# Attention over eight positions: score matmuls in four column groups, and weights spread to channels from three bf16 parts

### Which function is being tuned?

```python
qkv = x @ in_proj_weight.T + in_proj_bias
q, k, v = jnp.split(qkv, 3, axis=-1)            # each to (t, b, h, d), t = 8, b = 512, h = 16, d = 16
p = (pos @ pos_proj_weight.T + pos_proj_bias).reshape(-1, h, d)
ac = jnp.einsum('tbhd,sbhd->bhts', q + r_w_bias, k)
bd = _rel_shift(jnp.einsum('tbhd,rhd->bhtr', q + r_r_bias, p))[..., :t]
attn = jax.nn.softmax((ac + bd) * scale, axis=-1)
ctx = jnp.einsum('bhts,sbhd->tbhd', attn, v).reshape(t, b, e)
return ctx @ out_proj_weight.T + out_proj_bias
```

### Which lines change?

Scores: the 32 rows of two neighbouring keys form one of four groups; a score matmul has 32 output columns and writes to the 32 PSUM rows of its group, and `pair` orders the products so that neighbouring ones fall into different groups. TensorE does them four at a time in the odd steps. Weights: after the softmax, ScalarE and VectorE split each weight into three bf16 parts (hi, mid, lo), by three copies and two subtractions; the parts of one group are turned back by one set of four bf16 matmuls, so that 3 x 32 rows hold them, and `weigh` becomes one bf16 matmul of 96 rows per chunk. There are four turns back and four copies to `w_row` per query instead of one each, in steps 4 to 7; VectorE's `share` moves from step 3 to step 2. The position sums inside the products stay as they are.

```diff
+    GROUPS = 4
+    PARTS = 3
+    TWO = T // GROUPS
+    ROW = TWO * NH
+    def pair(i):
+        r, c, j = i // (HC * GROUPS), i // GROUPS % HC, i % GROUPS
+        return TWO * j + r, c, j, slice(ROW * j, ROW * (j + 1))
...
-    heads = sb("heads", [P, PAIRS, P])
-    unheads = sb("unheads", [P, PAIRS, P])
+    heads = sb("heads", [P, TWO, HC, ROW])
+    unheads_f = sb("unheads_f", [PARTS * ROW, TWO, HC, P])
+    unheads = sb("unheads", [PARTS * ROW, TWO, HC, P], BF16)
+    identb = sb("identb_a", [P, P], BF16)
...
-    w_row = sb("w_row", [P, S])
+    split = sb("split", [P, 4, GROUPS, PARTS, ROW], BF16)
+    rest = sb("rest", [P, 4, P])
+    w_row = sb("w_row", [PARTS * ROW, GROUPS, S], BF16)
...
+                    s, c, j, rows = pair(i)
                     pe.wait_ge(score_vector.sem, score_vector.at(t, f"prod{i}"))
-                    mm(ps[:, 0, :], heads[:, i, :], prod[:, i % AHEAD, :], i == 0, i == PAIRS - 1).then_inc(score_tensor.sem, 1)
+                    mm(ps[rows, 0, :], heads[:, s % TWO, c, :], prod[:, i % AHEAD, :], i < GROUPS, i >= PAIRS - GROUPS)\
+                        .then_inc(score_tensor.sem, 1)
...
-            def turn_back(t):
-                pe.wait_ge(soft_vector.sem, soft_vector.at(t, "w"))
+            def turn_back(t, j):
+                if j:
+                    pe.wait_ge(soft_scalar.sem, soft_scalar.at(t, f"w{j - 1}"))
+                else:
+                    pe.wait_ge(soft_scalar.sem, soft_scalar.at(t, "lo"))
                 for n in range(4):
-                    last = nc.tensor.transpose(ps[:, 1, n * P:(n + 1) * P], s_tok[:, n, :], ident[:])
+                    last = mm(ps[0:PARTS * ROW, 1, n * P:(n + 1) * P], split[:, n, j, :, :].rearrange("p q r -> p (q r)"), identb[:],
+                              True, True)
                 last.then_inc(soft_tensor.sem, 1)
             def weigh(t, s):
-                if s == 0:
-                    pe.wait_ge(soft_scalar.sem, soft_scalar.at(t, "w"))
+                if s % TWO == 0:
+                    pe.wait_ge(soft_scalar.sem, soft_scalar.at(t, f"w{s // TWO}"))
...
-                    last = mm(ps[:, 2 + 2 * (s % 2) + c, :], unheads[:, s * HC + c, :], w_row[:], True, True)
+                    last = mm(ps[:, 2 + 2 * (s % 2) + c, :], unheads[:, s % TWO, c, :], w_row[:, s // TWO, :], True, True)
...
-                    if scored is not None:
-                        score(scored, range(s * HC, (s + 1) * HC))
+                    if scored is not None and s % 2:
+                        score(scored, range((s - 1) * HC, (s + 1) * HC))
                     if softened is not None and s == 0:
                         turn(softened)
-                    if softened is not None and s == 5:
-                        turn_back(softened)
+                    if softened is not None and s >= 4:
+                        turn_back(softened, s - 4)
...
                 nc.scalar.activation(s_tok[:], s_tok[:], ACT.Exp).then_inc(soft_scalar.sem, 1)
-                act.wait_ge(soft_tensor.sem, soft_tensor.at(t, "back"))
-                if not isinstance(t, int) or t:
-                    act.wait_ge(mix_tensor.sem, mix_tensor.at(t - 1, f"w{T - 1}"))
-                nc.scalar.activation(w_row[:], ps[:, 1, :], ACT.Copy).then_inc(soft_scalar.sem, 1)
+                parts = split[:].rearrange("p n j q r -> p n q j r")
+                left = rest[:].rearrange("p n (j r) -> p n j r", j=GROUPS)
+                act.wait_ge(soft_vector.sem, soft_vector.at(t, "w"))
+                nc.scalar.activation(parts[:, :, 0], s_tok[:].rearrange("p n (j r) -> p n j r", j=GROUPS), ACT.Copy).then_inc(soft_scalar.sem, 1)
+                act.wait_ge(soft_vector.sem, soft_vector.at(t, "rest1"))
+                nc.scalar.activation(parts[:, :, 1], left, ACT.Copy).then_inc(soft_scalar.sem, 1)
+                act.wait_ge(soft_vector.sem, soft_vector.at(t, "rest2"))
+                nc.scalar.activation(parts[:, :, 2], left, ACT.Copy).then_inc(soft_scalar.sem, 1)
+                for j in range(GROUPS):
+                    act.wait_ge(soft_tensor.sem, soft_tensor.at(t, f"back{j}"))
+                    if not isinstance(t, int) or t:
+                        act.wait_ge(mix_tensor.sem, mix_tensor.at(t - 1, f"w{TWO * j + TWO - 1}"))
+                    nc.scalar.activation(w_row[:, j, :], ps[0:PARTS * ROW, 1, :], ACT.Copy).then_inc(soft_scalar.sem, 1)
...
+            V.tensor_copy(identb[:], ident[:]).then_inc(pos_vector.sem, 1)
+            V.tensor_copy(unheads[:], unheads_f[:]).then_inc(pos_vector.sem, 1)
...
+            def split_rest(t, n):
+                taken = split[:].rearrange("p n j q r -> p n q j r")[:, :, n]
+                left = rest[:].rearrange("p n (j r) -> p n j r", j=GROUPS)
+                whole = s_tok[:].rearrange("p n (j r) -> p n j r", j=GROUPS) if n == 0 else left
+                dve.wait_ge(soft_scalar.sem, soft_scalar.at(t, ("hi", "mid")[n]))
+                V.tensor_tensor(left, whole, taken, ALU.subtract).then_inc(soft_vector.sem, 1)
...
-                    if softened is not None and s == 3:
+                    if softened is not None and s == 2:
                         share(softened)
+                    if softened is not None and s in (3, 4):
+                        split_rest(softened, s - 3)
```

More of the change, by code:

```diff
@@ L938, in attention @@
     pos_scalar = Steps(sem("pos_scalar"), ["p", "rows"])
-    pos_vector = Steps(sem("pos_vector"), ["bq", "gap_w", "p_gap", "gap"])
+    pos_vector = Steps(sem("pos_vector"), ["bq", "identb", "unheads", "gap_w", "p_gap", "gap"])
     norm_tensor = Steps(sem("norm_tensor_a"), ["mean", "var"])
@@ L947, in attention @@
     score_vector = Steps(sem("score_vector"), [f"prod{i}" for i in range(PAIRS)])
-    soft_tensor = Steps(sem("soft_tensor"), ["turn", "back"])
-    soft_scalar = Steps(sem("soft_scalar"), ["exp", "w"])
-    soft_vector = Steps(sem("soft_vector"), ["max", "sub", "sum", "rcp", "w"])
+    soft_tensor = Steps(sem("soft_tensor"), ["turn"] + [f"back{j}" for j in range(GROUPS)])
+    soft_scalar = Steps(sem("soft_scalar"), ["exp", "hi", "mid", "lo"] + [f"w{j}" for j in range(GROUPS)])
+    soft_vector = Steps(sem("soft_vector"), ["max", "sub", "sum", "rcp", "w", "rest1", "rest2"])
     mix_tensor = Steps(sem("mix_tensor"), [f"w{s}" for s in range(T)])
@@ L967, in _ @@
                 (pos_b[:], a["pos_b"]), (o_b[:], a["o_b"]), (r_r[:], a["r_r"]),
-                (heads[:], a["heads"]), (unheads[:], a["unheads"]),
+                (heads[:], a["heads"]), (unheads_f[:], a["unheads"]),
             ):
@@ L1067, in _ @@
             for i in range(PAIRS):
-                s, c = divmod(i, HC)
-                last = mm(ps[:, 0, 0:T], heads[:, i, :], p_gap[:, c, s:s + T], i == 0, i == PAIRS - 1)
+                s, c, j, rows = pair(i)
+                last = mm(ps[rows, 0, 0:T], heads[:, s % TWO, c, :], p_gap[:, c, s:s + T], i < GROUPS, i >= PAIRS - GROUPS)
             last.then_inc(pos_tensor.sem, 1)
@@ L1194, in multiply @@
                 for i in pairs:
-                    s, c = divmod(i, HC)
+                    s, c, _, _ = pair(i)
                     if i >= AHEAD:
@@ L1686, in lay_out @@
     a['r_w'] = fl(f('L1_attn_r_w_bias')); a['r_r'] = fl(f('L1_attn_r_r_bias'))
-    hd = np.zeros((P, 8, 2, 8, 16), np.float32)
-    for s in range(8):
+    hd = np.zeros((P, 2, 2, 2, 16), np.float32)
+    for s in range(2):
         for c in range(2):
             for p in range(P): hd[p, s, c, s, c*8 + p//16] = 1
-    hd = hd.reshape(P, 16, P)
-    a['heads'] = hd; a['unheads'] = hd.transpose(2,1,0)
+    hd = hd.reshape(P, 2, 2, 32)
+    a['heads'] = hd; a['unheads'] = np.tile(hd.transpose(3,1,2,0), (3,1,1,1))
     a['g1_w'] = f('L1_ffn_gate_w1').T; a['g1_b'] = fl(f('L1_ffn_gate_b1'))
```

### What did one profiled run look like?

One profiled execution on the slowest core, in us unless ns is written; L12 is line 12 of the kernel. 1 busy time (PEld: TensorE's weight loads), 2 busy tenths in 40 slices (PEclk: granted clock), 3 DMA queues, 4 the chain that ended last, 5 costly groups with the idle time before them and its releaser, 6 DMA issues. The chain is left out here.

```text
span 2833.3 us, 20673 instructions
## 1 busy us (share of the span) xinstructions
PE 2471.3 (87%) x6116; PEld 1071.5 (38%) x6116; DVE 2183.7 (77%) x2352; ACT 810.4 (29%) x1138; POOL 45.7 (2%) x32
## 2 busy tenths in 40 slices
PE   6776899889988988988998896798899999798999
PEld 2322433433343333333334332234344444343443
DVE  2898999899899989989989998995445999753000
ACT  2432432432342243243233323231132000120121
POOL 0000000000000000000000000000000000320000
PEclk8888899999999989999999997998999999999999
DMA  4000000000000000000000000000100000448231
GB/s 160 30 0 0 30 1 0 30 0 0 15 15 0 0 30 0 0 20 11 0 6 24 0 0 0 0 0 0 38 0 1 0 0 0 175 165 317 77 108 52
DMA packets 30190, 92.71 MB, mean 33 GB/s; under 512 B 6096, under 2 KB 17160, under 8 KB 23200
## 3 DMA queue, kind: packets, MB, share of 16 engines
q1 hardware_dynamic: 25264, 65.67, 6.8%
q10 hardware_dynamic: 2304, 16.78, 1.4%
q0 software_dynamic: 2544, 9.44, 0.9%
HBM read 67.76 MB, written 24.12 MB: 32 GB/s over the span
## 5 line engine op out<-in xcount | busy, mean ns | idle before, releaser
L719 DVE TENSOR_TENSOR_SCAN scan_region<-scan_region 128x512 f32<-128x512 f32 x512 | 599.0, 1211 | 13.8 <-ACT scan_region L366 0.9
L427 PE MATMUL ps<-scan_region,ident 128*128 128x512 f32 x1024 | 535.7, 649 | 3.0 <-DVE scan_region L727 3.0
L366 ACT ACTIVATE scan_region<-delta,a_neg 128x512 f32<-128x512 f32 x512 | 340.8, 713 | 618.8 <-DVE scan_region L719 617.8
L427 PE MATMUL ps<-bc,pick_state 96*128 96x512 bf16 x512 | 207.6, 409 | 166.6 <-DVE scan_region L727 152.5
L714 DVE TENSOR_TENSOR scan_region<-du,ps 128x1024 f32<-128x1024 f32 x256 | 312.3, 1220 | 27.9 <-PE ps L427 15.8
L727 DVE TENSOR_TENSOR scan_region<-scan_region,ps 128x1024 f32<-128x1024 f32 x256 | 311.1, 1215 | 12.2 <-DVE route_region L817 3.6
L427 PEld LDWEIGHTS ps<-scan_region,ident 128*128 128x128 f32 x1024 | 214.7, 210 | 182.6 <-issue 159.2
L427 PE MATMUL ps<-mx,up_w 128*128 128x512 f32 x512 | 252.0, 615 | 11.5 <-DVE m_act L747 11.5
L427 PE MATMUL ps<-m_act,down_w 128*128 128x512 f32 x512 | 239.6, 592 | 0.3 <-DVE m_act L752 0.3
L427 PEld LDWEIGHTS ps<-bc,pick_state 96*128 96x128 bf16 x512 | 53.1, 104 | 382.8 <-DVE scan_region L727 265.2
L387 ACT ACTIVATE m_act<-ps 128x512 f32<-128x512 f32 x160 | 95.4, 596 | 310.0 <-PE ps L427 310.0
(11 more groups left out here) (206 smaller groups left out, 2624.3 us busy)
## 6 DMA issues: line engine op xcount, KB each, us to landing
tw<-in_tw_dram SPq DMA_DIRECT2D x16, 1024.0 KB, 12.7
own_w<-mixed ACTq DMA_DIRECT2D x16, 1024.0 KB, 8.2
tw<-own_w SPq DMA_DIRECT2D x16, 1024.0 KB, 7.3
x_in<-in_x_dram SPq DMA_DIRECT2D x15, 1024.0 KB, 5.0
out_dram<-x_in POOLq DMA_DIRECT2D x8, 512.0 KB, 7.7
part_w<-base_part POOLq DMA_DIRECT2D x6, 512.0 KB, 6.6
w_base<-part_w SPq DMA_DIRECT2D x48, 64.0 KB, 4.4
up_w<-in_up_dram SPq DMA_DIRECT2D x1, 2048.0 KB, 10.5
```

Of the source, the lines that this page charges most:

```text
L366: last = A.activation(dA[:, k % 2, i, :], delta[:, c, :], ACT.Exp, scale=a_neg[:, c, n:n + 1])
L427: return nc.tensor.matmul(o, w, x, start=first, stop=last)
L719: last = V.tensor_tensor_scan(hs[:, i, :], dA[:, k % 2, i, :], hs[:, i, :], 0.0, ALU.mult, ALU.add)
```

### How long did it take before?

| | before |
|---|---|
| median of 3 runs | 2838.52 us (2828.95 to 2842.71) |
| span of the profiled execution, on core 0 | 2833.3 us |
| mean granted TensorE clock | 0.942 of 2.4 GHz |
| TensorE matmul busy | 2471.3 us, 87% of the span |
| TensorE weight load busy | 1071.5 us, 38% |
| VectorE busy | 2183.7 us, 77% |
| ScalarE busy | 810.4 us, 29% |
| query loop, from first score to last output projection | about 2162 to 2450 us of the span |

### Faster or slower?

Change in run time: +0.65%.

| | before | after |
|---|---|---|
| median | 2835.55 us (6 runs, 2828.95 to 2842.71) | 2853.53 us (6 runs, 2852.23 to 2858.86) |
| ratio after / before | | 1.0065, 95% interval 1.0051 to 1.008 |
| span of the profiled execution | 2833.3 us | 2850.6 us |
| mean granted TensorE clock | 0.942 | 0.919 |
| TensorE matmul busy | 2471.3 us | 2384.4 us |

The account below looks back on a forecast made before the run. The prediction took VectorE to bound the query loop. From 2838.5 us it added 22 us for seven passes of 3.1 us and took off 3 us at the start, giving 2857 us, range 2846 to 2868.

Parts of the forecast that it names:

- VectorE binds the loop, so freeing TensorE gains nothing there.: Query loop: VectorE, busy 39.58 and 39.59 of 40 us, sets the pace; what TensorE sheds does not by itself shorten a query.
- The way named to "not slower": Loop: busy TensorE stretches VectorE's rows through shared memory; 7% less VectorE work, some 18 us, gives 2839 us; within 0.5%: 0.25.
- Two subtractions at 0.69 us, 1.4 us per query.: VectorE in the query loop: two new 512-column subtractions per query, each like an existing 0.69 us one, add 1.4 us.
- A wait of 1.7 us because the weighing of step 5 stands behind the first turn back.: VectorE idles 1.7 us per query: ScalarE's lo copy 0.63, four small matmuls about 0.4, two weighings about 0.7 us.
- the 409 ns rows named for them: TensorE: existing single bf16 matmuls of 409 ns with 104 ns weight loads, which the new weighing matmuls were expected to resemble.
- Seven passes times 3.1 us, 22 us.: Query loop: seven passes have both a softmax and a mix, each 3.1 us longer, 22 us in all.
- 3 us back at the start.: Start: of VectorE's 7 us of idling, 3 us are regained, since a chain of four turns and copies follows.
- the start was called the only place where TensorE is ahead: Start of the kernel: TensorE busy 32.14 of 34 us, VectorE 27.07; claimed as the only such place.

### Why was the prediction right, and which terms were off?

The change was forecast to make the kernel slower, 2857 us, and it took 2853.53 us, 0.65% more than before. The main cause: VectorE sets the pace of the query loop, and the change gives it 1.2 us of new subtractions per query and a new 2.27 us wait for TensorE, while in the middle of the loop all that it takes away is TensorE's time. Two runs show both terms. With the step 5 weighing put ahead of the first turn back the wait was gone from the middle of the loop, a query fell from 36.89 to 34.54 us and the kernel took 2839.16 us, the same as before within the interval (ratio 0.9999 to 1.0021). With the subtractions left out (all three parts then hold the whole weight) a query took 33.35 us, as before (33.33), and the kernel 2830.55 us.

- *VectorE binds the loop, so freeing TensorE gains nothing there.* Right. The score half of the change alone took 4 us in 40 from TensorE, and a query stayed at 33.35 us; VectorE's rows did not move (products 744 ns before, 745 ns with that half alone, 743 ns after; parts 1211, 1214 and 1212 ns). The way named to "not slower", that a busy TensorE stretches VectorE's rows, is refuted by the same numbers.
- *Two subtractions at 0.69 us, 1.4 us per query.* Right in kind, a little large. Each row is 0.68 us long, but the next operation starts 0.60 us after it begins; two cost 1.21 us, by the 34.54 us query.
- *A wait of 1.7 us because the weighing of step 5 stands behind the first turn back.* The mechanism was right, the size too small: 2.27 us. (The 1.7 us counted two weighings as 0.7 us, where two of the 409 ns rows named for them make 0.82; this is not what was missing.) The term that was mis-sized is TensorE's part: its turns and weighings were taken at the length they have at full speed. But TensorE had been idle for 8.76 us by then in one pass, and in all seven passes the stretch ran at a granted clock of 0.50 (1.2 GHz). From the first turn to VectorE's start it took 1.55 us. With useless projections filling the idle stretch the clock was 1.00 (2.4 GHz) in four passes, the same way took 0.90 us, and the wait was 1.61 us, near the size forecast; in a fifth the clock was still 0.54, and there the wait was 2.17 us. So 0.66 us per query, some 4.6 us over seven, is the slow clock. The Trainium skill, "TensorE: Matmul & The Clock Gate", part 1, says that the array falls to half its clock when idle and returns to the full one after sustained work; the 0.50 after 8.76 us of idling and the 1.00 after the projections agree. Why one pass behind the same projections ran at 0.54 stays open.
- *Seven passes times 3.1 us, 22 us.* Seven was right; measured 7 x 3.55 = 24.9 us.
- *3 us back at the start.* Near, but incomplete. From the first product to the first part the change gave 2.6 us (34.04 to 31.49); this is not sharp, for in the run with useless projections, which are not in that stretch yet, it took 33.24 us. Besides, the position sums' 32 matmul records fell from 3.63 to 0.44 us, right ahead of the first product, which came 2.3 us sooner after their start, and a wait in the last pass shrank by 1.5 us, though the start was called the only place where TensorE is ahead. These edges gave about 6 us. The loop was 3 us under and the edges 3 us under, so the two misses cancelled. That the rise came out so near, 18.5 us forecast (2838.5 to 2857) and 18.0 measured, is luck; the mechanism is not.

The two halves of the change pull in opposite directions. The scores in four groups alone took 2825.21 us (ratio 0.9959, 0.9947 to 0.9972); the bf16 spreading of the weights, added to it, costs 28 us: in the main seven passes of 3.55 us, and 3.6 us between the first product and the first part (31.49 us instead of 27.89), where there is one more pair of subtractions and VectorE waits for the chain of turns and copies. With the subtractions left out that stretch took 30.43 us, so by that run the chain of turns and copies is most of the 3.6 us.

### What carries over to other kernels?

Find the engine that is full in the stretch before counting what a change saves elsewhere: here 16 us of TensorE work per 40 us bought nothing in the middle of the loop, and 1.2 us of new work on the full engine was paid in full. When a chain is lengthened, look at what stands behind its first wait in each engine's own order: an instruction that needs nothing from the chain can be held up by it, and moving it one place forward here gave back 14 of the 18 us. Price a hand-over to TensorE after a long idle stretch at the slow clock: here the same turns and weighings took 1.55 us at 0.50, after 8.76 us of idling, and 0.90 us at 1.00.

### What was not expected of the hardware?

Four score matmuls with 32 output columns each, in different column groups, ran side by side here even in f32: at a granted clock of 1.00 the eight records of four such matmuls took 1.06 us, where eight f32 records with 128 output columns, of the output projection, took 3.60 us. TensorE's timeline of the changed kernel, with 32 columns:

```profile
2191.07 1.06 PE L991 MATMUL ps<-prod,heads 128*32 128x512 f32 x8
```

and in the kernel before with 128:

```profile
2307.70 3.60 PE L977 MATMUL ps<-mix,x_in 128*128 128x512 f32 x8
```

That is 3.4 times faster. The Trainium skill, "TensorEngine Tiling (Array Packing)", says under Key Properties that tiles work independently and can run matmuls in parallel, and under Theoretical Speedup gives up to four times for one dimension of 32 or less; the 3.4 times agree. And more work on TensorE made a wait shorter: three projections instead of one took VectorE's wait from 2.27 to 1.61 us in four passes, with the clock at 1.00 instead of 0.50, though the kernel as a whole did not gain from it (2860.1 us).
